# Fewer transfers for the maxima's rows, two output banks at the end, and a new order of steps in a 16-batch transformer layer

### What does this kernel compute?

```python
def cond_layer(x, t_emb, ...):             # norms are logmap0 / expmap0 on rows of 256
    sh_a, sc_a, g_a, sh_m, sc_m, g_m = split(t_emb @ w_ada + b_ada, 6)
    xm = expmap0(layer_norm(logmap0(x)) * (1 + sc_a) + sh_a)
    q, k, v = (to_heads(plin(xm, w, b)) for w, b in qkv)       # 16 heads of 16
    attn = softmax(einsum('bhqd,bhkd->bhqk', q, k) / 4)
    x = mobius_add(x, expmap0(g_a * logmap0(plin(from_heads(attn @ v), w_o, b_o))))
    xm = expmap0(layer_norm(logmap0(x)) * (1 + sc_m) + sh_m)
    return mobius_add(x, expmap0(g_m * logmap0(plin(plin(xm, w_f1), w_f2))))

def attn_layer(h):
    Q, K, V = h @ wq, h @ wk, h @ wv
    local = softmax(where(window_of_64, Q @ K.T / 4, -inf)) @ V
    GQ = h @ wgq; GK, GV = pool(h @ wgk), pool(h @ wgv)        # 64 latents
    rem = softmax(where(causal_latents, GQ @ GK.T / 4, -inf)) @ GV @ r_out_w
    return (sigmoid(gl(Q)) * local + sigmoid(gr(Q)) * rem) @ w_out

def experts(z):
    w = top-2 of softmax(z @ Wg.T + bg)
    h = relu(z @ Wi.T + (z @ A[e].T) @ B[e].T)                 # per expert e, F = 1024
    return sum over e of w[e] * (h @ Wo.T)

x = x + attn_layer(cond_layer(x, cond_1024))
x = x + experts(modulated_linear(x, cond_1024))
```

### What was edited?

Three things are changed.

- The layout of the 24 maxima is turned from (row group, half, kind) to (half, kind, row group). Four rows that go to the partitions 32 apart then stand together, and six transfers of four partitions each take the place of eight transfers of one partition each. The bytes are the same.
- In the last batch the tokens 128 to 255 of the experts' output are summed in `psq[:, 0, 0:256]` and not in `pso`. The first half has a mark of its own (`ob0`), and each half is stored by a transfer of its own.
- The order strings of PE, DVE, ACT, POOL and SP are new; many lines of them differ, mostly by steps that stand a few places from where they were. The numbers of steps are the same.

```diff
 "PE": [
   "A*An*qqqq******hh*a**aa*aaanaaooqqqqnoohhqqaqqaaanaaahaqhooaqqaqaaoaaoaNahooFFhanaaqoaaoaaqqaqoopppppphh",
-  "mmoommaaaaaaNnaFFqqqqakoonkkhhkkqkwowawwopwppwpawpepemeqqmqaNmFmeaaFeaehaeeaeehkeekeeeeeekkkNnokFFowawww",
-  "pawpwpwopoppNqmqqmFFmqamaanpaeahakhookppkkkoekowwawweaqwqpppweamewemeeqmeemqeaaeaeeeheeeaapNokhnokFFkpok",
+  "mmoommaaaaaaNnaFFqqqqakoonkkhhkkqkwowawwopwppwpawpepemeqqmqaNmFmeaaFeaehaeeaeehkeenkeeeeeeNkFkFkookwpwaw",
+  "wpwpwpaowpoNpqmqqmFFmqamaanpaepahpakhekqeqkkkooekwewawwewoeaaopppwemweemeeqmeeemeeqqapaeapphaaknhekNqFFo",
...
 "SP": [
-  "nwxxwxx*****AAAnNn*nnNnxnmNxnmNewxNnmxNnmexwNnNmexwnmewxNnNmewxnmewNnNmewnmewNmewNmewNmNewmewmewmewee",
+  "nwxxwxx*****AAAnNn*nnNnxnmNxnmNewxNnmxNnmexwNnmNexwnmewxNnNmewxnmewNnNmewnmewNmewNmewNmNewmewmewmewee",
...
-        nmv = nm.rearrange("p t (x j) -> p t x j", j=3)
+        nmv = nm.rearrange("p t (e j i) -> p t i e j", e=2, j=3)
...
-        rows = [landing(f"d_rows{i}", 8) for i in range(2)]
+        rows = [landing(f"d_rows{i}", 6) for i in range(2)]
...
-        def experts_out(b):
-            return pso[:, :] if b == nb - 1 else pg.where["ob", b][:, :]
+        def experts_out(b, t):
+            if b == nb - 1:
+                return psq[:, 0, 0:256] if t else pso[:, 0:256]
+            return pg.where["ob", b][:, 256 * t:256 * t + 256]
...
-                            last = mm(ob[:, 256 * t:256 * t + 256],
-                                      R2[:, f, 256 * j + 128 * t:256 * j + 128 * t + 128], WoT[:, 2 * f + j, :],
-                                      f + j + t == 0, f == 3 and j == 1)
+                            last = mm(experts_out(b, t), R2[:, f, 256 * j + 128 * t:256 * j + 128 * t + 128], WoT[:, 2 * f + j, :],
+                                      f + j + (t if b < nb - 1 else 0) == 0, f == 3 and j == 1)
+                        if b == nb - 1 and f == 3 and not t:
+                            last.then_inc(*pe_last.mark(b, "ob0"))
...
-                full = psq.rearrange("p i (e k n) -> p (i e) k n", e=2, k=2)
+                full = psq.rearrange("p i (e k n) -> p i e k n", e=2, k=2)
-                    red(nmv[:, n, :, 0:2], full, ALU.max, True)().then_inc(*s.mark(b, m))
+                    red(nmv[:, n, :, :, 0:2], full, ALU.max, True)().then_inc(*s.mark(b, m))
...
-                    w.wait_ge(*pe_moes[b].at(b, "ob"))
-                    stt(xr[:, t, :], experts_out(b)[:, 256 * t:256 * t + 256], w12[:, t, 1:2], xr[:, t, :], ALU.mult,
+                    w.wait_ge(*(pe_last.at(b, "ob" if t else "ob0") if b == nb - 1 else pe_moe.at(b, "ob")))
+                    stt(xr[:, t, :], experts_out(b, t), w12[:, t, 1:2], xr[:, t, :], ALU.mult,
...
-                for x in range(8):
-                    i, ee = x // 2, x % 2
-                    p = 32 * i + 16 * (1 - ee)
-                    e.dma_start(QK2[b % 2][p:p + 1, ee, 0:768].rearrange("p (j n) -> p j n", j=3),
-                                NMT[3 * x:3 * x + 3, :]).then_inc(rows[b % 2].sem, 16)
+                for ee in range(2):
+                    for j in range(3):
+                        o = 12 * ee + 4 * j
+                        e.dma_start(QK2[b % 2][16 * (1 - ee):128:32, ee, 256 * j:256 * j + 256],
+                                    NMT[o:o + 4, :]).then_inc(rows[b % 2].sem, 16)
...
             def moe(b):
                 yield
+                if b == nb - 1:
+                    for t, done in ((0, out_done[b % 2]), (1, out_last)):
+                        w.wait_ge(*dve_moe.at(b, f"x{t}"))
+                        e.dma_start(out[b, 128 * t:128 * t + 128, :], XR[b % 2][:, t, :]).then_inc(done.sem, 16)
+                    return
```

More of the change, by code:

```diff
@@ L34 @@
         "A*An*qqqq******hh*a**aa*aaanaaooqqqqnoohhqqaqqaaanaaahaqhooaqqaqaaoaaoaNahooFFhanaaqoaaoaaqqaqoopppppphh",
-        "mmoommaaaaaaNnaFFqqqqakoonkkhhkkqkwowawwopwppwpawpepemeqqmqaNmFmeaaFeaehaeeaeehkeekeeeeeekkkNnokFFowawww",
-        "pawpwpwopoppNqmqqmFFmqamaanpaeahakhookppkkkoekowwawweaqwqpppweamewemeeqmeemqeaaeaeeeheeeaapNokhnokFFkpok",
[L37 to L43, removed]
+        "mmoommaaaaaaNnaFFqqqqakoonkkhhkkqkwowawwopwppwpawpepemeqqmqaNmFmeaaFeaehaeeaeehkeenkeeeeeeNkFkFkookwpwaw",
+        "wpwpwpaowpoNpqmqqmFFmqamaanpaepahpakhekqeqkkkooekwewawwewoeaaopppwemweemeeqmeeeemeeqapaeapphaaknhekNqFFo",
+        "okkekqkwoqwwawoawNppwpwmeFFmeqemeneaemeaaeeaheeeeeeaapkhookppkokokeqekwewwwawqpppweaqwmeqemeeameemaeeaah",
+        "eeeeenNeaaFhFookpeqkppokkokNekwewFFwwawqppawpewmeqemeeqmeeaenmaaeaheeeeeeaakhookpeqkkokpokpwwawwewqpppwe",
+        "awqmeqapmepemeemaeeaeeaheeeeeNeFFaakhookpnkqqqqokokNekwaewwaweaawnppwpwmeeFemeeFmeeameepaeeeeeehppaakhoo",
+        "keqkkokeokwewwawqqwqaawppwpeeaaemeepmeemeemaheaeeeeeNankhFFookppkkokeqokNwewwaweqawqpwpwppeamppmeqemeema",
+        "eeaeeaheeeeeeeaakhookeFkokokeFkwawwweawepppwemweemeeameemaeeeeeeaaaNepakooFFkepokokkepkwNwwwwppwepwemeFF",
+        "emepmeempeepkeeekeekkkNekwewwwewFewpweppeFmepmeemeempeepkeeekeekkkekwewwwewpewpwpepmepemeepeemeemeeeeeek",
+        "ekekkkekwwwwweppwpwememeemeemeeeeeekeeekekekkekwewwweweeweeweeeeeeeeeeeeeeeeeeeeeeeeeeee",
     ],
@@ L46 @@
         "*ssssPPPPPPPPPPPPPPPPPPPPPPPPPPPPPPPPPPPPPPPPPPPAssssnnnnnnnAAssssPPsPsPsPqPsqPsPsPsPqqqPssPsPsqPsqPsqPs",
-        "qPsqPsqPqPqPqPqPhhhhPPPP*P*P*P*PPPPPPPPPPPPPPsP*sPsPs*P*P*P*P*Pn*Pn*Pn*Pn*Pn*oPnoPnoP*ooqoqoPoPoPoPoPqoq",
-        "oqoPoPoPoqPnqPnqPnqPnqPnqPnqPnqPqPqPhhhhooPPPPPPPPffPqfqffffffffffqfqfqfffffqfnqfnqfnqfnqnqnqnqfqfqfhfff",
+        "qPsqPsqPqPqPqPqPhhhhPPPP*P*P*P*PPPPPPPPPPPPPPs*Ps*P*P*s*Ps*nP*nP*nP*nP*nP*o*onPonPooqoqoPoPoPoPoPqoqoqoP",
+        "oPoPoqnPqnPqnPqnPqnPqnPqnPqPqPqPhhhhooPPPPPPPPffPqfPqfPfPfPfffffffqfqfqfffffqfnqfnqfnqfnqnqnqnqfqfqfhfff",
         "PPPPPhPhPhPPPqPPoPoPoPoPoPPoPoPoPqPoPoPoPoPoPqPoPqPoPoqPoPPPPPPPqPqPqPqPqqqqqqoohNNNfNfNhNfhNfhfofofofoF",
@@ L53 @@
         "ogogogooogqNgNgNgNgNgNgwNgwgwgwgwgwgwwoopwfwffsfsfsfsffffffffffffffffffwffpfpfffPPPPPPPPPPPPPPPmePqePePe",
[L54 to L62, removed]
@@ L63 @@
-        "NgNgNgNgNfNfNgfgfffffgfwfwfegfwfewfewfefefFfefefefFfwfewfeweFfeFfwfwfqfeFfeFpeFpqeFeFeFeFeFeFeFeFwgmqggg",
[L64 to L77, removed]
+        "PePePqePqmePqePePePePemePqmeFePqePqePqePqePqePqeFePFPqFPqFPqFPhFPFPFPFPFFFFeFhhhengngengngngngngggggggeN",
@@ new lines @@
+        "gNgNgNgNgNgNgggggggeeFFFFoFoFoFoFoFowFowFowpwFowFowFwowFoososswoswogoggggggggggggwgpgpNoNoNgNgNgNgNgffqg",
+        "fgfgfgmfqfgfgfqmfqfFfFmfqfmfqfqfFfqfFfqfFqfFqfFpfqFnqFnqFnqfhfFnfFnfFnfFfnFsssshhhggqggegegegegqegegegeg",
+        "egqegegegegegegegegeoeoeoegoeoegogwowogwowowogwowowoooowweooffpfpfffffffffffmfwfefffffffmfefqffmfeffPPPP",
+        "PPPmPPPPPPPPPPPPPPPPeeqPPPPPPqPqPqPqPqPqpqPqPqPqPhPsPsPsPsPhhhnnnnnnnNNNNNNNqFFoFoFoFoFoFFFoFoFoFoFoFoFo",
+        "eoeoeoeoeoqggwqwgegegegqwgewgewgewgwgwgoNgoNgeNwNgwNgNfNgfgefgefgefgpgfpgfegfefefewgfegmfeFfeFfeFfmfqfFf",
@@ new lines @@
+        "FmfqfefqfqmfqfeqfqfqfqfefqFfqFnhFnFnFneFnFnFnFFgggggggggggeeggggghhhpgggggggogooosssoosgogooooooooooooff",
+        "qfffffffffffffwfwffefefwfewfewfewfewewefefwfwfqfefePePeqpPepPePePePePePePePePePPPPPqPPPPPwPPPPPmPqPPPPPP",
+        "qmPqPePqPqmPqPePqmPqPqeqqhneNnNnNnNnNnNnNeehhhFFoFoFoFoFoFFFoFoFoFoFoFoFoqoposossogosggggggggggggggggoog",
+        "NgNgNgNgNfNfNgfgfffffgfwfwfegfwfewfewfefefFfefefefFfwfewfeweFfeFfwfwfqfeFfeFpeFpqeFeFeFeFeFeFeFeFwgmqggg",
+        "gggmeggqggmqeqnqmqeqngqngqnqnqnqnghgggggggggegggeehhhooooooooooooooooqpossssooffwfwfwfwfwfffwfwfwfffffff",
@@ new lines @@
+        "fffwfwfqffffqfpfpfePePePePePePePePePePPPPwePePePePePeqePePemqePePePePpqmqPqPqPqPqPqPmqeqPqPmhPPePPPPPPPP",
+        "PeneNnNnNnNnNnNnNeeFFFFFhhhFFFFFFFoFoFoFoooogooooooogoooqgqggggggqqqggggqNqNoNqNoNqNgqNgqgqfqfqwqfwfhfgf",
+        "gfgfgfgfgfgwfgwfwfwfwfwfegfenfenfenfenfenfenfewenwfegfefpfepfefeeeeeeeweeemFmeFFFmeFFFFFFmFeFFFFpegggggg",
+        "gggggggggggggggggeeggghhhooooooooooooooqooooowwffwfewfewfewfewfewfefqfefefefeeeqfwfewfeqfeqfefefefefefef",
+        "qfeqfepfpfwfqfqPqPqPqPqPqPqPhPPPPPPPPPPPPPPPmePPPpmePPmePPmPPPePPPPPPPPPPPNeNehhhNnNnNnNnNnnnFFoFoFoFoFo",
@@ new lines @@
+        "FFFoFoFoFoFoFoFooooooggqggoogggNgNgNwNwNfNfNgfwfgwfgwfgwfgwfgwfgfgfgfgefgegegefqefgefgefefefqwefwefqefge",
+        "fgefeeefefpepwefefefefpmmqqmeqqqmqqeqqqqheeeehhhoooooooooooooooooFooeefefeFefFefFwefwefFefFefFefwefwefwe",
+        "fwefwewefFefFefFefFefFwefwefFfFfFfpfpfgfffffPgPmwPePgPgPgPgPgPgPmPePgPgPmPePgPgPgPmPgPgePgPgPgPgPgPgPgPg",
+        "PgPPPPgPgPPPPPPPPeeNNNNNNNpoooooFoooFoFoFoFoFoFoFoFoFoFFFFFggggoogggggffegegfegfegfefefefefgefwfewNfwNfw",
+        "NfwNfwNfwNfwNfewfewfegfegfegfefgepepfefefegfegfegfgwgPgPPPPgmgPFPPPPPFeFmFPFPFpmeFPFPFPmFPFPeFPFPFPFPPPP",
@@ L78 @@
+        "PgPgPgPgPgPgePgPgPgPgPgPgPgPPgPgPgPggggggggggNNNNNNNeewwwwwwwwwwFeeeeeeeeeeeeeeeweeeepepeeeFFFmFFFFpmeFF",
+        "meFFmFFFeggggggggggggeggggggggggggggeewwwwwwwwwweeeeeeeeeepepeeweeeeeeeeeepmmeememeeeeeeeeeeeeeewewewewe",
```

(33 more changed lines are left out.)

### What did one profiled run look like?

How to read it: one execution, slowest core, us unless ns; L and a number is a source line. 1 busy time by engine, 2 the same in 40 slices (tenths; PEclk the granted TensorE clock), 3 DMA queues, 4 the chain that set the end, 5 groups by cost and what they waited for, 6 DMA issues and landing times.

```text
span 1191.3 us, 32796 instructions
## 1 busy us (share of the span) xinstructions
PE 1124.7 (94%) x13168; PEld 808.3 (68%) x13168; DVE 866.5 (73%) x3425; ACT 678.5 (57%) x1415; POOL 241.1 (20%) x336
## 2 busy tenths in 40 slices
PE   6878979999999999999999999999999999999997
PEld 2545545767577677777777677777767777777776
DVE  5999978887977885969677893877477896652332
ACT  1567757566665756476574765557474744434231
POOL 2222022041104130121203121132202220210111
PEclk8989979999999999999999999999999999999999
DMA  9420100001010001010000100000000000000000
GB/s 329 110 85 15 37 16 15 24 15 48 18 29 29 28 16 42 2 43 28 20 24 3 33 29 20 15 21 15 7 15 27 22 17 19 12 11 20 11 10 18
DMA packets 27337, 38.59 MB, mean 32 GB/s; under 512 B 3520, under 2 KB 21312, under 8 KB 27184
## 3 DMA queue, kind: packets, MB, share of 16 engines
q1 hardware_dynamic: 25280, 34.29, 9.0%
q10 hardware_dynamic: 1904, 2.20, 0.6%
HBM read 31.79 MB, written 4.29 MB: 30 GB/s over the span
## 4 chain that ended last, share of the span: by engine, by line
PE 74%; ACT 10%; DVE 8%; issue 4%; POOL 2%; DMA 1%; ACTq 0%; DVEq 0%; POOLq 0%
PE psg L452 44%; PE psq L452 16%; PE pso L452 8%; PE psg L455 6%; ACT PQ L1446 3%; DVE nm L988 2%; POOL M L1793 2%; ACT JA L1457 1%; DMA QK<-in_w 1%; ACT M L1446 1%; DVE R L985 1%; DVE TU L985 1%; ACT QK L1446 1%; POOL R L1818 1%; DVE JD L1001 0%
## 5 line engine op out<-in xcount | busy, mean ns | idle before, releaser
L1446 ACT ACTIVATE PQ<-psq 128x2048 f32<-128x2048 f32 x112 | 210.1, 1876 | 63.0 <-PE psq L452 62.7
L1818 POOL TENSOR_TENSOR R<-R,rhoT 128x256 f32<-128x256 f32 x128 | 93.9, 756 | 420.5 <-ACT R L1446 420.5
L452 PE MATMUL psq<-QK 32*128 32x128 f32 (+5 forms) x3360 | 130.7, 305 | 3.1 <-DMA QK<-in_w 3.1
L452 PE MATMUL psg<-zT,WiT 128*128 128x256 f32 x480 | 115.0, 382 | 2.8 <-DVE R L985 2.7
L452 PEld LDWEIGHTS psq<-QK 32*128 32x128 f32 (+2 forms) x3360 | 98.1, 166 | 27.5 <-issue 22.6
L452 PE MATMUL pso<-PQ,Vg 128*32 128x256 f32 (+2 forms) x2048 | 110.3, 347 | 4.5 <-ACT PQ L1446 3.3
L452 PE MATMUL psg<-WoT,R 128*128 128x256 f32 x480 | 108.8, 381 | 0.0
L988 DVE TENSOR_REDUCE nm<-psq 128x16 f32<-128x2048 f32 (+1 forms) x48 | 92.8, 1932 | 16.0 <-PE psq L452 15.0
L1446 ACT ACTIVATE R<-psg 128x512 f32<-128x512 f32 x60 | 35.7, 595 | 115.6 <-PE psg L452 115.6
L452 PEld LDWEIGHTS psg<-zT,WiT 128*128 128x128 f32 x480 | 86.7, 190 | 17.4 <-DVE R L985 4.3
L452 PEld LDWEIGHTS psg<-WoT,R 128*128 128x128 f32 x480 | 89.0, 190 | 13.1 <-issue 1.2
(11 more groups left out here) (233 smaller groups left out, 2285.1 us busy)
## 6 DMA issues: line engine op xcount, KB each, us to landing
bcB<-ada_rows SPq DMA_DIRECT2D x16, 384.0 KB, 3.4
bcA<-ada_rows SPq DMA_DIRECT2D x15, 384.0 KB, 3.4
X<-in_x SPq DMA_DIRECT2D x16, 256.0 KB, 2.9
XR<-in_x SPq DMA_DIRECT2D x16, 256.0 KB, 2.7
out<-XR SPq DMA_DIRECT2D x16, 256.0 KB, 2.1
QK<-NMT SPq DMA_DIRECT2D x128, 3.0 KB
WiT<-in_WiT SPq DMA_DIRECT2D x1, 1024.0 KB, 5.0
WoT<-in_WoT SPq DMA_DIRECT2D x1, 1024.0 KB, 8.0
```

Of the source, the lines that this page charges most:

```text
L452: return e.matmul(o, lhsT, rhs, start=start, stop=stop, skip_group_check=True)
L1446: return e.activation(o, i, func, **kw)
L1818: e.tensor_tensor(R4, R4, rhoT[:, :], ALU.mult).then_inc(*pool_moe.mark(b, f"r{f}{j}"))
```

### What were the times without the change?

| what | value |
|---|---|
| median of three runs | 1190.38 us (1189.36 to 1191.55) |
| the profiled execution | 1193.09 us |
| span of the profiled execution | 1191.3 us |
| PE busy | 1124.7 us (94%) |
| DVE busy | 866.5 us (73%) |
| ACT busy | 678.5 us (57%) |
| POOL busy | 241.1 us (20%) |
| `QK<-NMT` transfers | 128, 3.0 KB each |
| chain that ended last, share of PE / ACT / DVE / issue | 74% / 10% / 8% / 4% |

### Did it help?

About level: a run takes 0.19% less time than it did.

| | before | changed |
|---|---|---|
| median, 18 runs each | 1190.62 us (1188.1 to 1193.38) | 1187.80 us (1184.85 to 1193.93) |
| ratio, 95% interval | | 0.9981 (0.9972 to 0.9990) |
| span of the profiled execution | 1191.3 us | 1183.5 us |
| mean granted clock in it | 0.986 | 0.991 |

The kernel became 0.19% faster, 2.3 us by the ratio. The two profiled executions stand 7.8 us apart, more than three times as much; that is the first thing to explain.

What follows compares the result with a forecast made beforehand. The prediction took TensorE to bound the kernel outside its two ends. From 1190.4 us it subtracted 0.4 for the transfers, 0.5 for the end and 1.1 for the new order: 1188.4 us, range 1184.6 to 1192.0.

Steps and rivals of the forecast that it cites:

- the term for the smaller store: At the kernel's end: the smaller last transfer saves perhaps 0.1 us.
- two terms that work only together: Maxima's rows in six transfers, 0.4 us in all, and the new order of steps, 1.1 us net, added separately.
- No matmul is removed: Whole kernel: TensorE stays busy for 1124.75 us of the 1191.3 us span; only the 66.6 us idle can move.
- The transfers, counted with 0.4 us in all: Maxima's rows, every batch: six issues land 1.4 us sooner, but TensorE fills the wait with expert work; 0.4 us saved.
- The end: After the last matmul: first half's vector operation and issue run beside the last matmuls, 0.44 us; with smaller transfer 0.5 us.
- The new order, 1.1 us net on its own: Middle of the kernel, about 20 us idle: steps moved one or two places to suit earlier rows save 1.1 us net.
- The other side: Sixteen batches: a too-early step blocks its queue, quarter microsecond each, giving 1194 us; slower by over 0.2% had chance 0.17.

### Why was the prediction right, and where its steps missed?

The forecast was 1188.4 us, 2.0 us less than before; the 18 runs gave 1187.8 us and a ratio of 0.9981, which is 2.3 us. The total held, but the term for the smaller store was mis-sized, and two terms that work only together were added as if each worked alone.

**The main cause.** About two thirds of the gain comes from the new order of steps and the six transfers for the maxima's rows acting together. The measure is the clock-free span: the span of each run multiplied by its mean granted clock, averaged over the runs. The kernel before has 1175.5 us, the new order alone 1175.6 us, and the new order with six transfers 1174.05 us, 1.55 us less than before. The new order puts the scores that read the rows close behind the maxima: in one batch they start 6.52 us after the maxima's copy with six transfers, while with eight TensorE stands for 0.77 us, until the rows have landed 7.36 us after the copy. The rest is the end: with two output banks and two half transfers 0.39 us go from the matmul and vector part and 0.40 us from the store, read between two traces that ran these matmuls at the full clock, 9.06 against 8.67 us and 2.60 against 2.20 us. The sum of 1.5 and 0.8 us is 2.3 us; the whole change measured 2.5 us in one series and 2.3 us in another.

**"No matmul is removed, so PE's 1124.75 us stay, and the change can only move idle time."** Right for the matmuls, 13168 in both. PE's busy time still fell to 1120.4 us in the profiled pair, because busy time contains the matmuls at the lower clock, and one execution had 34.1 us of that and the other 20.5 us. Over the two long series the kernels lose the same to it (13.2 and 13.3 us), so the gain measured there is not owed to it, but the single profile of each can't be compared in its totals.

**The transfers, counted with 0.4 us in all, although issues that end 1.4 us sooner in sixteen batches would be 22 us.** The reason was right: TensorE has expert work to do while the rows travel, and in the old order no trace shows it waiting for them. Six transfers and two banks in the old order came to a clock-free span of 1174.9 us, the two banks alone to 1174.6 us, with errors of 0.3 and 0.2 us, so no gain of the transfers is seen there. The time per issue was mis-sized: I took 0.69 us for each and had 4.1 us for six, and they take 3.23 to 3.56 us, so the issues end 1.9 to 2.3 us sooner.

**The end: 0.44 us because the first half's addition runs beside the last matmuls, and perhaps 0.1 us from the smaller transfer.** The first term measured 0.39 us. The second measured 0.40 us, four times my guess: the 256 KB transfer takes 2.1 us to land and one of 128 KB takes 1.7 us. The Trainium skill, page "DMA: Bandwidth & Descriptors", section "Anatomy of one DMA", fits a fixed 2.0 us and the bytes over 436 GB/s to transfers issued from GpSimd, by which 128 KB less would be worth 0.3 us, an estimate; this trace, of SyncE's transfers, has 0.4 us.

**The new order, 1.1 us net on its own.** This is the step that failed. Alone it gained nothing, and in the stretch between the maxima of batch 1 and of batch 15 it took 878.60 us against 878.02 us. In that kernel PE or its weight load waits three times for the rows, up to 1.2 us, which is the rival mechanism that the prediction named, a step put too early that blocks the queue behind it. Two of these waits account for 1.1 us of delay against the changed kernel. With six transfers in place the waits are gone and the same stretch takes 877.12 us. I had written that the steps were moved to suit rows that land sooner, and then added the two terms as if they were independent. Their sum of 1.5 us is close to what the pair brings together (1.55 us), but all of that is joint. This closeness is luck: the 1.1 us was an estimate without a working behind it. The total is lucky in the same way.

**The other side: 1194 us, if a step put too early blocks its queue for a quarter microsecond in each of sixteen batches.** The mechanism exists, but its waits are seen only with eight transfers, in three batches and not in sixteen, and even there the kernel came out level with the one before and not 4 us slower.

**What stays open.** The traces place 0.9 us of the pair's 1.55 us in the stretch from batch 1 to batch 15. The other 0.6 us, known to a few tenths only, isn't located. It is not seen behind batch 15's maxima: from their copy to the last batch's first weighted sum every kernel takes 62.2 us, and from there, with two banks and at the full clock, the old order takes 8.67 us to the last addition as the new one does. It would then lie before batch 1's maxima, and there two executions of the changed kernel already differ by 1.2 us (233.22 and 234.39 us). What in the old order the new one does better was not isolated either: no part of the new strings was tried alone.

### What carries over to other kernels?

A shorter transfer is worth nothing while its reader has other work, until the schedule is moved up to use it; a schedule moved up for it costs a wait without it. Test such a pair together as well as apart, and don't add the single effects. When a difference is a few tenths of a per cent, look at the granted clock of every run before you read two profiles against each other, and compare stretches in which both ran at the same level. Here the changed kernel's gain was 2.3 us, and its profile stood 7.8 us below the other.

### What did the runs show that was not expected?

- Much of the spread from run to run goes with TensorE's mean clock: the spans of 18 runs of the changed kernel cover 1183.0 to 1192.0 us, with a standard deviation of 2.2 us, and multiplied by the mean clock 1.0 us. The profiled executions of the kernels have their lower level in the first 200 us and near the end.
- An issue on SyncE's queue took 0.65 us when it copied three rows (3 KB) into one partition and 0.50 us when it copied four rows (4 KB) into four partitions, each a median over all batches.
- Halving the last store, 256 to 128 KB, took 0.4 us off its 2.1 us.
